# A macaron block on eight cores: the fifth product's bank copied by ScalarE, work at phase borders in another order

## The edit

- ScalarE copies the fifth product's bank (position 4) to a third slice of `sbuf`; VectorE adds it from there, and TensorE's seventh product waits for the copy.
- In a phase M, the second SiLU reads `tmp` and the gate's other factor `tmp2`; ScalarE runs it, and VectorE the end of the hidden tile, in the next group.
- At phase borders VectorE handles the last results ahead of weight sums; slab sums stand ahead of the variance and 1/sigma; 1/sigma is spread after the first group's seventh product. Two weight loads of the second group wait for the last plane.
- The last QKV group writes its two heads for tokens 0 to 511 right into the attention's tiles, and the other heads of those four tiles are fetched after products 5, 6 and 7 of that group.
- In the attention ScalarE takes three of four output evictions, VectorE one.

```diff
-        sbuf = sb(st, "sbuf", [128, 2, 512], F32)
+        sbuf = sb(st, "sbuf", [128, 3, 512], F32)
...
+        def plane(h):
+
+            return Y.rearrange("p (n h t) -> p n h t", n=4, t=128)[:, :, h, :]
...
+                n0 = 4 if is_last(G) else 0
                 g.wait_ge(vp, VP(G, 8))
-                g.dma_start(out=qkvD[:, :, bot, :].rearrange("n p t -> p n t"),
-                            in_=x4[:, 1, :].rearrange("p (n t) -> p n t", t=128)
+                g.dma_start(out=qkvD[n0:, :, bot, :].rearrange("n p t -> p n t"),
+                            in_=x4[:, 1, 128 * n0:].rearrange("p (n t) -> p n t", t=128)
                             ).then_inc(qst[1], 16)
                 if is_last(G):
-
-                    g.wait_ge(pd, 7 * G + 5)
                     for i in (0, 1):
                         g.wait_ge(qst[i], 16 * 23)
-                    for lo, hi in ((0, 15), (16, 31), (32, 48)):
-                        g.dma_start(out=atile(0)[:, lo:hi, :], in_=qkvD[0, :, lo:hi, :]
-                                    ).then_inc(atl[0], 16)
+                    for n, pos in enumerate((4, 5, 6, 6)):
+                        if n == 2:
+                            g.wait_ge(vp, VP(G, 3))
+                            g.dma_start(out=qkvD[n0:, :, top, :].rearrange("n p t -> p n t"),
+                                        in_=x4[:, 0, 512:].rearrange("p (n t) -> p n t", t=128)
+                                        ).then_inc(qst[0], 16)
+                        g.wait_ge(pd, 7 * G + pos + 1)
+                        for lo, hi in ((0, 15), (16, 31), (32, 48)):
+                            g.dma_start(out=atile(n)[:, lo:hi, :], in_=qkvD[n, :, lo:hi, :]
+                                        ).then_inc(atl[n], 16)
+                    continue
...
-            for h in (15, 31):
-                g.dma_start(out=atile(0)[:, h, :], in_=qkvD[0, :, h, :]).then_inc(atl[0], 16)
-            g.wait_ge(pd, 7 * first(OO))
-            for n in range(1, 8):
-                if n >= 4:
-                    g.wait_ge(mvt, 2 * (n - 4) + 2)
+            for n in range(4, 8):
+                g.wait_ge(mvt, 2 * (n - 4) + 2)
                 g.dma_start(out=atile(n), in_=qkvD[n]).then_inc(atl[n % 4], 16)
...
+                if index(G) == 0 and PHASE[G] in PM:
+                    sy.wait_ge(pm[4], PM[PHASE[G]])
+                if index(G) == 0 and PHASE[G] in (AP, CP):
+                    sy.wait_ge(pl[4], PL[PHASE[G]])
+                if index(G) == 0 and PHASE[G] == OO:
+                    sy.wait_ge(atl[3], 48)
...
-                t.wait_ge(sc, 2 * G + pos - 1)
+                t.wait_ge(sc, 3 * G + pos - 1)
             if pos == 5 and G >= 1:
                 t.wait_ge(vp, VP(G - 1, 7))
             if pos == 6:
-                t.wait_ge(vp, VP(G, 6))
-            if ph in LNN and (index(G), pos) in ((0, 5), (1, 0)):
-                t.wait_ge(arb, 2 * LNN[ph] + 2)
+                t.wait_ge(sc, 3 * G + 3)
+            if ph in LNN and index(G) == 1 and pos < 2:
+                t.wait_ge(arb, 2 * LNN[ph] + pos + 1)
...
-                if i == 0 and ph in LNN and pos == 4:
+                if i == 0 and ph in LNN and pos == 6:
...
+        def s_silu_end(s, G):
+
+            s.wait_ge(vp, VP(G, 11))
+            if index(G) >= 1:
+                s.wait_ge(vh, mno(G - 1) + 1)
+            s.activation(gb[:, 0, :], tmp[:, :], AF.Silu, bias=b12sb[:, mtile(G):mtile(G) + 1]
+                         ).then_inc(ag, 1)
...
-            if pos < 2:
+            if pos in (0, 1, 4):
                 s.wait_ge(pd, 7 * G + pos + 1)
                 if pos == 0 and G >= 1:
                     s.wait_ge(vp, VP(G - 1, 11 if KIND[G - 1] == "M" else 10))
-                    if KIND[G - 1] == "M":
-                        s.wait_ge(ag, 2 * mno(G - 1) + 2)
                 if pos == 1 and G >= 1:
                     s.wait_ge(vp, VP(G - 1, 9 if KIND[G - 1] == "M" else 8))
-                s.activation(sbuf[:, pos, :], bank(G, ORDER[pos]), AF.Copy).then_inc(sc, 1)
-            if ph in LNN and index(G) == 0 and pos == 2:
+                if pos == 4 and G >= 1:
+                    s.wait_ge(vp, VP(G - 1, 6))
+                s.activation(sbuf[:, pos if pos < 2 else 2, :], bank(G, ORDER[pos]), AF.Copy
+                             ).then_inc(sc, 1)
+            if ph in LNN and index(G) == 0 and pos == 4:
...
+                if pos == 6 and is_last(G):
+                    s_silu_end(s, G)
+            if G == last(QQ) and pos == 6:
+
+                s.wait_ge(pd, 7 * G + 7)
+                s.wait_ge(vp, VP(G, 5))
+                s.activation(plane(31), x4[:, 1, 0:512].rearrange("p (n t) -> p n t", t=128),
+                             AF.Copy).then_inc(axq, 1)
...
-                    evict_av(cp, b, 0, sav)
-                    evict_av(cp, b, 1, sav)
+                    for j in (0, 1, 2):
+                        evict_av(cp, b, j, sav)
...
+                if cg < 3:
+                    v_combo(v, 2 + cg)
                 if cg == 2:
-                    v_combo(v, 2)
-                    v_combo(v, 3)
+                    v_combo(v, 5)
             v.wait_ge(amb, 2)
             v.wait_ge(ts, 8)
             v_center(v, AM, 4, 0)
             v_center(v, AM, 4, 1)
+            v_sums(v, AM, 2)
+            v_sums(v, AM, 3)
             v_variance(v, 0)
-            v_combo(v, 4)
-            v_sums(v, AM, 2)
+            v_sums(v, AM, 6)
             v_rsigma(v, 0)
-            v_combo(v, 5)
-            v_sums(v, AM, 3)
-            v_sums(v, AM, 6)
...
-            if kind == "M" and pos == 0 and i >= 1:
+            if kind == "M" and pos == 2 and i >= 1:
...
-                    v.wait_ge(ag, 2 * mno(G) + 1)
-                    v.tensor_mul(tmp[:, :], bank(G, 4), r0).then_inc(vp, 1)
+                    if i >= 1:
+                        v.wait_ge(vh, mno(G - 1) + 1)
+                    v.tensor_mul(tmp2[:, :], bank(G, 4), r0).then_inc(vp, 1)
...
-                v.wait_ge(pd, 7 * G + 5)
+                v.wait_ge(sc, 3 * G + 3)
                 step(4)
-                v.tensor_add(s4, s4, bank(G, 2)).then_inc(vp, 1)
+                v.tensor_add(s4, s4, s1).then_inc(vp, 1)
...
-                    v.tensor_mul(s3, s3, r0).then_inc(vp, 1)
-                if kind == "Q":
+                    v.tensor_mul(tmp[:, :], s3, r0).then_inc(vp, 1)
...
+                if kind == "Q" and is_last(G):
+                    v.tensor_mul(plane(15), s3.rearrange("p (n t) -> p n t", t=128),
+                                 r0.rearrange("p (n t) -> p n t", t=128)).then_inc(vp, 1)
...
-                v_combo(v, q)
                 v_planes(v, G - 1, 0)
+                v_combo(v, q - 1)
                 v.wait_ge(amb, 2 * n + 1)
                 v.wait_ge(pl[5], PL[ph])
                 v_center(v, ph, 5, 0)
@@ -1191,38 +1230,41 @@
                 v.wait_ge(pm[4], PM[ph])
                 v.wait_ge(vl, 6 * l + 6)
                 v_center(v, ph, 4, 1)
-                for i in (0, 1):
-                    v.wait_ge(ls[i], 32 * (15 if ph == QQ else 30))
-                v_variance(v, n)
+                v_combo(v, q)
                 v_sums(v, ph, 2)
-                v_rsigma(v, n)
                 v_combo(v, q + 1)
                 v.wait_ge(pm[1], PM[ph])
                 v_sums(v, ph, 3)
                 v_combo(v, q + 2)
+                for i in (0, 1):
+                    v.wait_ge(ls[i], 32 * (15 if ph == QQ else 30))
+                v_variance(v, n)
                 v.wait_ge(pm[0], PM[ph])
                 v_sums(v, ph, 6)
+                v_rsigma(v, n)
             elif ph in (AP, CP):
+                v_hidden_end(v, G - 1)
+                v_combo(v, q - 1)
                 v_combo(v, q)
-                v_hidden_end(v, G - 1)
-                v_combo(v, q + 1)
                 v.wait_ge(pl[4], PL[ph])
                 v.wait_ge(pl[5], PL[ph])
                 v.wait_ge(ax, 1 if ph == AP else 2)
-                v.wait_ge(vp, VP(G - 1, 12))
+                v.wait_ge(vh, mno(G - 1) + 1)
                 v.wait_ge(vs, 32 if ph == AP else 64)
                 v_sums(v, ph, 2)
+                v_combo(v, q + 1)
                 v.wait_ge(pl[1], PL[ph])
                 v_sums(v, ph, 3)
                 v_combo(v, q + 2)
                 v.wait_ge(pl[0], PL[ph])
                 v_sums(v, ph, 6)
             else:
+                v_combo(v, q - 1)
                 v_combo(v, q)
                 v_combo(v, q + 1)
                 v_attention(v)
...
-                    evict_av(v.tensor_copy, b, 2, vav)
                     evict_av(v.tensor_copy, b, 3, vav)
...
+                G, pos = divmod(q - LAG, 7)
+                turned = pos >= 5 and is_last(G)
+                if q % 7 >= 2 and q >= ahead and not turned:
                     v_combo(v, q)
-                G, pos = divmod(q - LAG, 7)
                 v_post(v, G, pos)
+                if q % 7 >= 2 and turned and pos == 5:
```

(78 more changed lines are left out.)

## The program it belongs to

```python
x = x + 0.5 * ffn(layernorm(x))      # w12: 4096 -> 2*4096, silu(x1)*x2, w3: 4096 -> 4096, biases
x = x + attention(layernorm(x))      # Wq, Wk, Wv, softmax, Wo
x = x + 0.5 * ffn(layernorm(x))      # the same weights again
# the attention of one token runs over its own heads:
scores = einsum('bshd,bstd->bsht', q, k) / sqrt(128)      # h: 32 query heads, t: 32 key heads
out = einsum('bsht,bstd->bshd', softmax(scores), v)       # 8 key/value heads, each repeated 4 times
```

## Where the time went without the edit

| what | before |
|---|---|
| time, median of 3 runs | 3642.98 us (3642.51 to 3644.88) |
| span of the profiled execution, slowest core | 3640.7 us (its own time, the eight cores 3625.1 to 3640.7) |
| TensorE busy | 3446.3 us, 95% |
| VectorE busy | 2778.5 us, 76% |
| ScalarE busy | 1076.4 us, 30% |
| chain that ended last | PE 87%, DMA 5%, DVE 4%, issue 3% |
| DMA over the kernel | 213 GB/s of HBM traffic |
| DMA from 870 to 900 us (border AM to AP) | 326 GB/s, engines 0.99 busy, TensorE busy 19.15 of 30 us |
| attention, 1927 to 2005 us | VectorE busy 64.83 of 78 us, TensorE 54.34 at a granted clock of 0.50 |

### One profiled run, no edit

The page is one execution under the profiler, slowest core; times in us unless marked ns, Lnnn a source line. Parts: engine busy times, 40 slices in busy tenths (PEclk is TensorE's granted clock), DMA queues, the critical chain, the costliest instruction groups (busy, mean ns, idle before and its releaser), DMA issues.

```text
span 3640.7 us, 47961 instructions; the slowest of 8 cores (3625.1 to 3640.7 us)
## 1 busy us (share of the span) xinstructions
PE 3446.3 (95%) x16360; PEld 1548.0 (43%) x16360; DVE 2778.5 (76%) x2608; ACT 1076.4 (30%) x1188; POOL 411.7 (11%) x731
## 2 busy tenths in 40 slices
PE   4899999998999979999995999979999999989999
PEld 1344444443444424444444344434444444434444
DVE  3877787777878777777777878778787778777776
ACT  4222222221544421122114333322222222223332
POOL 1000000000222210000000222210000000001111
PEclk8999999999999989999995999989999999999999
DMA  9466556657788865665564688874444444477775
GB/s 162 151 190 196 174 180 188 195 181 258 248 281 264 282 217 194 206 205 189 186 207 160 203 269 269 286 244 181 186 168 190 197 187 170 183 257 268 262 253 182
DMA packets 138430, 770.78 MB, mean 212 GB/s; under 512 B 20779, under 2 KB 28976, under 8 KB 65616
## 3 DMA queue, kind: packets, MB, share of 16 engines
q1 hardware_dynamic: 78624, 570.51, 45.1%
q0 software_dynamic: 59568, 197.22, 18.2%
HBM read 681.70 MB, written 94.37 MB: 213 GB/s over the span
## 4 chain that ended last, share of the span: by engine, by line
PE 87%; DMA 5%; DVE 4%; issue 3%; ACT 0%; POOL 0%; DVEq 0%; another core or an unknown queue 0%; ACTq 0%; POOLq 0%
PE ps L544 86%; DMA T<-xp 3%; DVE Y L997 1%; DMA T<-xT 1%; DVE wcb L978 1%; PE ps L551 1%; DVE T L927 1%; DMA Y<-qkvD 0%; DVE smn L1262 0%; DVE mxb L1251 0%; POOL T L333 0%; DVE T L987 0%; DMA qkvD<-x 0%; ACT Y L792 0%; ACT wcb L758 0%
## 5 line engine op out<-in xcount | busy, mean ns | idle before, releaser
L544 PE MATMUL ps<-T,wcb 128*128 128x512 bf16 x8704 | 1934.5, 382 | 54.8 <-ACT sbuf L856 21.0
L978 DVE TENSOR_TENSOR wcb<-wst 128x2048 bf16<-128x2048 f32 x680 | 1550.2, 2285 | 30.9 <-DMA wst<-w_t 25.7
L544 PE MATMUL ps<-Y,wcb 128*128 128x512 bf16 x6528 | 1442.4, 381 | 35.6 <-DVE sbuf L1098 31.2
L544 PEld LDWEIGHTS ps<-T,wcb 128*128 128x128 bf16 x8704 | 849.9, 98 | 1103.2 <-issue 105.9
L544 PEld LDWEIGHTS ps<-Y,wcb 128*128 128x128 bf16 x6528 | 640.4, 98 | 816.4 <-issue 53.9
L758 ACT ACTIVATE wcb<-wst 128x2048 bf16<-128x2048 f32 x272 | 509.7, 1896 | 23.0 <-PE ps L544 23.0
L856 ACT ACTIVATE sbuf<-ps 128x512 f32<-128x512 f32 x272 | 161.5, 595 | 891.0 <-PE ps L544 882.7
L1098 DVE TENSOR_TENSOR sbuf<-sbuf,ps 128x512 f32<-128x512 f32 x136 | 93.5, 688 | 281.3 <-PE ps L544 281.3
L1085 DVE TENSOR_TENSOR sbuf<-sbuf,ps 128x512 f32<-128x512 f32 x136 | 93.5, 688 | 231.5 <-PE ps L544 231.5
L878 ACT ACTIVATE gb<-sbuf,b12sb 128x512 bf16<-128x512 f32 x64 | 46.2, 722 | 679.6 <-DVE sbuf L1132 679.6
L836 ACT ACTIVATE lnw<-xr 128x512 bf16<-128x512 f32 x120 | 75.0, 625 | 366.2 <-DVE xr L1144 197.6
(11 more groups left out here) (102 smaller groups left out, 1372.4 us busy)
## 6 DMA issues: line engine op xcount, KB each, us to landing
wst<-w_t SPq DMA_DIRECT2D x384, 1024.0 KB, 9.9
wst<-wq_t SPq DMA_DIRECT2D x64, 1024.0 KB, 8.7
wst<-wo_t SPq DMA_DIRECT2D x64, 1024.0 KB, 11.7
xr<-xT POOLq DMA_DIRECT2D x64, 256.0 KB, 4.9
x1T<-xr POOLq DMA_DIRECT2D x64, 256.0 KB, 6.7
wst<-wk_t SPq DMA_DIRECT2D x16, 1024.0 KB, 10.0
wst<-wv_t SPq DMA_DIRECT2D x16, 1024.0 KB, 8.5
xr<-x1T POOLq DMA_DIRECT2D x64, 256.0 KB, 4.6
```

The lines of the kernel that those rows point to most:

```text
L544: mm = t.matmul(bank(G, k), wcb[:, q % RING, c, :], slab[k][:, c, :], start=(c == 0 and pos in (0, 1, 4, 5)), stop=(c == 15), skip_group_c ...
L978: v.tensor_tensor(wcb[:, q % RING], wblk(G, i0), wblk(G, i1), op).then_inc(cd, 1)
```

## Expected

The prediction took TensorE to bound the kernel between phase borders; gains at phase starts, borders and attention summed to 62 us, cut to about 57 us for hidden waits, giving 3,586 us, range 3,562 to 3,610.

## On the chip

The kernel now needs 0.76% more time.

The changed kernel took 3,671.4 us against 3,643.9 us (medians): ratio 1.0076, 95% interval 1.0058 to 1.0094. It became slower by about 27 us where 57 us of gain were forecast.

What follows compares the result with a forecast made beforehand.

Steps and rivals of the forecast that it cites:

- Between the borders TensorE sets the time, so nothing is to be expected from the middle of a phase: Mid-phase: 3,440 products follow each other for 744 us on TensorE; work only moves between VectorE and ScalarE, no gain.
- The named way to a slower kernel: Every group: ScalarE's copy late for the seventh product, 0.5 us in 136 groups, 68 us, 3,654 us; chance of slower 0.02.
- TensorE's wait for the step that reads the fifth bank, at the starts of the six phases: First group of six phases: ScalarE's copy lifts 31.2 us of waits; sums and later 1/sigma leave 24 us gain.
- Holding back two weight loads: Later borders: delaying two 1 MB loads spares 6 us of traffic; half arrives in each of four borders, 12 us.
- Results ahead of weight sums, for the last hidden tile: Phase borders: results before sums cuts the 16 us wait for the last hidden tile; planes follow, so 4 us gain.
- Attention's tiles fetched earlier: Attention's first product: 19.1 us wait for tiles falls to some 3 us through in-place heads and earlier fetches, 16 us gain.
- One more output eviction of the attention given to ScalarE: Attention: frees 0.6 us of VectorE per block; TensorE nearly bounds, so 0.4 us over 16 blocks, 6 us gain.

## Review

### Why the prediction was wrong

The forecast was 3,586 us, a gain of 57 us; the kernel took 3,671.4 us, 27 us more than before.

**The main cause.** In AP and OO (the phases of w3 and wo whose results go into a next layer norm) ScalarE's copy of the fifth product's bank stands in its queue behind two weight casts and the copies and squares of results that the layer norm needs. Those wait for VectorE's results of the same group, while VectorE's next step waits for the copy. With this ring of waits a group takes 26.9 us in AP and 26.3 us in OO, where it took 25.3 us before: +25.1 and +14.7 us over the two phases. With the copy issued ahead of that work in ScalarE's queue, and nothing left out, the kernel took 3,614.9 us instead of 3,671.4 us, and the two phases fell from 404 and 395 us to 376 and 375 us. With the copy alone added to the kernel before it took 3,701.3 us for 3,645.2 us.

**"Between the borders TensorE sets the time, so nothing is to be expected from the middle of a phase": this is the step that failed.** The premise was true of the kernel before, though what followed each other in that stretch were 3,440 matmuls, 16 to a product. The conclusion took busy shares (VectorE 76%, ScalarE 30%) for slack. ScalarE at 31% made VectorE wait 5.6 us in each group of AP, because its queue reached the copy late, however idle it was otherwise. The Trainium skill, PSUM — Partial Sum Buffer, section "Engine vs sequencer instructions", has the queues of ScalarE and VectorE as strict FIFO; the trace agrees: a copy whose matmuls were done at about 1102.4 us started at 1105.03 us, right behind the cast that stood ahead of it.

**The named way to a slower kernel** was ScalarE's copy coming late for TensorE's seventh product in all 136 groups, 0.5 us each, 68 us. It had the right engine and the wrong victim. In mid-phase TensorE hardly waits for the copy itself (1.6 us in the stretch of 330 us in AP); VectorE does, and TensorE meets the delay at the small matmuls for the layer norm's statistics, 0.8 us at a time. It hits the 32 groups of AP and OO, not all 136: in the four other phases, where ScalarE makes no copies for a layer norm, VectorE waits 2.9 us a group for the bank's copy, and none of them got longer from first to last group.

**TensorE's wait for the step that reads the fifth bank, at the starts of the six phases, 24 us expected: nothing came.** The old wait (31.2 us) is gone, and two others took its place. At the start of AP TensorE waited 13.4 us for ScalarE's copy, which stood behind a result that VectorE gave only after its slab sums; at the start of OO 7.6 us. With the copy first, the way from AM's to AP's first results shortened from 798.7 to 791.8 us. At the starts of AM, QQ and CM, the phases behind a layer norm, 1/sigma, which the change puts behind the last slab sum, is one part: VectorE stood idle for 9.2 us in AM and 2.2 us in each of the others until it was spread. With 1/sigma back ahead of the last slab sum, beside the copy first, the kernel took 3,596.8 us. This brought 7.0 us in AM, but only 0.9 and 2.9 us in QQ and CM. The other part is read from the trace and was not tried by itself: VectorE, not TensorE, sets the pace there. In QQ, with the copy first, the seventh product began 11.5 us sooner after AP's last result than before (39.7 for 51.2 us), and 4.6 us of that went in one wait of the next group, for a bank copy that waited for VectorE's last result step.

**Holding back two weight loads, 12 us expected at four borders:** the planes (activation slabs fetched back from HBM) stand on the chain of the kernel before at these four borders, not at five, as the prediction read it. Their part of the chain fell by 3.4, 5.2, 4.7 and 5.2 us, more than the 3 us each. What share of it reached the end was not tried by itself.

**Results ahead of weight sums, for the last hidden tile, 4 us:** the 16.0 us of waits are gone; TensorE waited 3.1 us for the planes at AP's start and 1.8 us at CP's instead, and the gain can't be told from the rest of these two borders.

**Attention's tiles fetched earlier, 16 us:** TensorE's wait for the first tile fell from 19.1 to 8.4 us, 10.7 us. A remaining wait of 3 us was too low: the fifth product that frees the first tile's place was over at about 1932 us, but GpSimd issued the fetch at 1938.43 us, since it first waited for VectorE's third result (1936.43 us) and stored it.

**One more output eviction of the attention given to ScalarE, 6 us:** from the first to the last block's first product 62.7 us became 56.5 us, 6.2 us less. The total is right, its make-up is not: TensorE was to hold the gain to 0.4 us in each of 16 blocks, but the last ten intervals got the full 0.6 us (4.55 to 3.95 us), and the first five together took 17.3 and 17.2 us. TensorE's granted clock was 0.50 in it, before and after.

With the two misplaced pieces of work, the copy and 1/sigma, put right, about 48 us of gain are there (3,644.9 to 3,596.8 us, on the last run's chip), and the place of one 0.6 us copy in ScalarE's queue cost 56.5 us. That 48 us is near the forecast 57 us is in part luck: on core 4, 14.0 of 44.1 us lie in AP, QQ, OO and CP from first to last group, where the forecast had nothing. Which part of the change gives them was not tried.

### What to carry to other kernels

Before moving a step to an engine that is 30% busy, read what stands ahead of it in that engine's queue, and whether any of it waits for the engine that will wait for the step; if so, add up the ring and compare it with the time that a group takes on the engine that sets the time (here 26.9 against 25.3 us). The Trainium skill, Perfetto Trace Analysis, section "Optimizing Scalar/DVE Operations", says that offloading from a saturated VectorE to ScalarE may make sense; here VectorE was 76% busy, and the offload alone added 56 us, while with the copy first in the queue the two phases were as short as without it. A wait removed in front of one engine gains only if the next wait behind it is shorter, so look two or three products further.

### What the runs showed that was not expected

Order alone decided between loss and gain: the same instructions took 3,671.4, 3,614.9 and 3,596.8 us with ScalarE's copy late, the copy first, and the copy first with 1/sigma early. Busy time of ScalarE told nothing of it: in 330 us of AP (one of the two slowed phases) it was busy for 152 us with the copy late and for 165 us with the copy first, as more groups fit into the stretch:

```profile
960.00:1290.00 330.00, 307.20 (x1390) 134.06 (x1416) 240.29 (x257) 152.16 (x207) 78.47 (x146) 1.00 0.80 253
```

```profile
960.00:1290.00 330.00, 327.20 (x1494) 144.45 (x1524) 257.96 (x275) 165.21 (x226) 88.25 (x164) 1.00 0.83 274
```

(Stretch, us, then busy time and instructions of TensorE, its weight loads, VectorE, ScalarE and GpSimd, the granted clock, the DMA engines' share and GB/s; first the changed kernel, then the one with the copy first.) TensorE was busy for 307 us in the one and for 327 us in the other, both at the full granted clock.
